# Judging's one-hots from eight tensor-scalar compares, and keep and neg flags loaded apart

### Which function is being tuned?

```python
e_feat = jnp.concatenate([x[rol], x[col], edge_attr], axis=-1)
h = jax.nn.relu(e_feat @ W1 + b1)
v = h @ W2 + b2
x_cand = jax.ops.segment_max(v, col, num_segments=num_nodes)
return jnp.maximum(x_cand, x[:, -v.shape[-1]:])
```

### Which lines change?

`make_hot` compares the row of numbers with each of eight scalars, one a partition, in an instruction of its own, where one instruction compared it with a broadcast tile. Keep and neg flags get semaphores and loads of their own: keep waits only for the keep scan, and neg is issued three steps later than before and waits only for the maximum's scan, which now waits for it. The tile `low_id` and the step that filled it are gone.

```diff
-    KEY_STEPS, KEY_PARTS = 10, 6
+    KEY_STEPS, KEY_PARTS = 9, 6
-    low_id = sb("low_id", [P, LOW, 2], f16)
...
-            def load_flags(it, b):
+            def load_flags(it, b, tile, of_edges, used, signal):
                 freed = awaited(sp, it * RING + (2 * b + 2 - RING))
                 sp.wait_ge(begun, 1)
-                await_count(sp, held, freed)
-                await_count(sp, topped, freed)
-                first = it * RING * CHUNK + 2 * b * CHUNK
-                for flags, kept in ((keep, D.keep), (neg, D.neg)):
-                    of_each = kept[stretch(first, (GROUPS - 1) * QUARTER + 2 * CHUNK)]
-                    of_each = bass.AP(of_each.tensor, of_each.offset, [[QUARTER, GROUPS], [0, FEAT], [1, 2 * CHUNK]])
-                    sp.dma_start(flags[:, 2 * b:2 * b + 2].rearrange("p s c -> p (s c)"), of_each).then_inc(flagged[b], 16)
+                await_count(sp, used, freed)
+                of_each = of_edges[stretch(it * RING * CHUNK + 2 * b * CHUNK, (GROUPS - 1) * QUARTER + 2 * CHUNK)]
+                of_each = bass.AP(of_each.tensor, of_each.offset, [[QUARTER, GROUPS], [0, FEAT], [1, 2 * CHUNK]])
+                sp.dma_start(tile[:, 2 * b:2 * b + 2].rearrange("p s c -> p (s c)"), of_each).then_inc(signal[b], 16)
+
+            def load_keep(it, b):
+                load_flags(it, b, keep, D.keep, held, kept_loaded)
+
+            def load_neg(it, b):
+                load_flags(it, b, neg, D.neg, topped, neg_loaded)
 
             def one(it, u):
                 load(it, u)
                 if brings_row(it, u):
                     load_row(it, u)
                 if u % 2 == 0:
-                    load_flags(it, u // 2)
+                    load_keep(it, u // 2)
+                if u % 2 and not (isinstance(it, int) and it * RING + u < 3):
+                    load_neg(*((it, 0) if u == 3 else (it - 1, 1)))
...
             over_steps(sp, one)
+            load_neg(TURNS - 1, 1)
...
-                dve.wait_ge(flagged[u // 2], it * 32 + 32)
+                dve.wait_ge(kept_loaded[u // 2], it * 16 + 16)
...
             def make_hot(it, u):
-                many = PICKED_LANES * P // 2
-                nc.vector.tensor_tensor(low_hot[:, u % 2].rearrange("p k (e t) -> p k e t", t=2),
-                                        low_row[:, u].rearrange("p (e t) -> p e t", t=2).unsqueeze(1).to_broadcast([P, LOW, many, 2]),
-                                        low_id[:].unsqueeze(2).to_broadcast([P, LOW, many, 2]), ALU.is_equal).then_inc(hotted, 1)
+                for k in range(LOW):
+                    last = nc.vector.tensor_scalar(low_hot[:, u % 2, k, :], low_row[:, u], S.node_id[:, k:k + 1], None, ALU.is_equal)
+                last.then_inc(hotted, 1)
 
             def top(it, u):
                 here = it * RING + u
                 dve.wait_ge(sent, here + 1)
+                dve.wait_ge(neg_loaded[u // 2], it * 16 + 16)
```

More of the change, by code:

```diff
@@ L1605, in judge_edges @@
     loaded = [sem(f"judge_edges{u}_loaded") for u in range(RING)]
-    flagged = [sem(f"judge_flags{b}_loaded") for b in range(2)]
+    kept_loaded = [sem(f"judge_keep{b}_loaded") for b in range(2)]
+    neg_loaded = [sem(f"judge_neg{b}_loaded") for b in range(2)]
     src_turned, edges_turned, spaced, held = (sem(f"judge_{what}") for what in (
@@ L1908, in _ @@
             link(nc.vector.tensor_copy(src_high[:], src_high_i[:].rearrange("p k l -> p (k l)")))
-            link(nc.vector.tensor_copy(low_id[:], S.node_id[:, 0:LOW].unsqueeze(2).to_broadcast([P, LOW, 2])))
             x_part = [S.split[:, :, c, :] for c in range(SPLITS)]
```

### What did one profiled run look like?

The page is one execution under the profiler, slowest core; times in us unless marked ns, Lnnn a source line. Parts: engine busy times, 40 slices in busy tenths (PEclk is TensorE's granted clock), DMA queues, the critical chain, the costliest instruction groups (busy, mean ns, idle before and its releaser), DMA issues. The chain is left out here.

```text
span 11635.2 us, 296734 instructions
## 1 busy us (share of the span) xinstructions
PE 9339.7 (80%) x116348; PEld 7314.3 (63%) x116348; DVE 8396.3 (72%) x10166; ACT 5081.8 (44%) x9306; POOL 7155.9 (62%) x6749
## 2 busy tenths in 40 slices
PE   3666666666666655999996999999999993999999
PEld 3555655565556545999994444444444441999998
DVE  5777777777777766878785666666666665787878
ACT  2555555555555544666662111111111110666666
POOL 6777777777777762313277777777777776131313
PEclk8555555555555557999998999999999996999999
DMA  6333333333333336999994222222222221999998
GB/s 111 101 106 108 108 108 109 107 110 104 110 106 110 110 87 229 367 352 365 347 359 141 78 79 76 76 78 79 76 75 78 78 77 55 364 348 352 348 351 319
DMA packets 952476, 1961.25 MB, mean 169 GB/s; under 512 B 311655, under 2 KB 550205, under 8 KB 951989
## 3 DMA queue, kind: packets, MB, share of 16 engines
q1 hardware_dynamic: 591353, 1680.11, 39.2%
q0 software_dynamic: 217344, 176.00, 8.4%
q10 hardware_dynamic: 143676, 103.81, 2.9%
HBM read 1581.02 MB, written 381.53 MB: 169 GB/s over the span
## 5 line engine op out<-in xcount | busy, mean ns | idle before, releaser
L208 POOL DMA_INDIRECT edge_rows<-table,edge_list x3136 | 2989.8, 953 | 1038.4 <-issue 995.5
L1700 POOL DMA_INDIRECT judge_edges_src_rows<-table,judge_ring x2560 | 2690.1, 1051 | 780.1 <-issue 778.9
L759 PE MATMUL attend_and_count_counts<-attend_and_count_hot_hi,attend_and_count_hot_lo 128*128 128x98 bf16 x15680 | 1568.5, 279 | 1103.4 <-DVE attend_and_count_hot_lo L786 773.0
L1542 POOL DMA_INDIRECT x_sb<-slot_sums,last_slot x588 | 929.3, 1580 | 2413.1 <-DMA slot_sums<-propagate_norm_whole 1244.7
L1809 PE MATMUL judge_edges_p_pick<-split,judge_edges_low_hot 128*128 128x384 bf16 (+1 forms) x13824 | 2327.1, 330 | 7.3 <-DVE judge_edges_src_rows L1867 4.4
L759 PEld LDWEIGHTS attend_and_count_counts<-attend_and_count_hot_hi,attend_and_count_hot_lo 128*128 128x128 bf16 x15680 | 1204.9, 132 | 1469.1 <-issue 743.6
L1809 PEld LDWEIGHTS judge_edges_p_pick<-split,judge_edges_low_hot 128*128 128x128 bf16 x13824 | 1337.2, 98 | 1095.4 <-issue 124.6
L886 ACT CAST attend_and_count_stage<-attend_and_count_counts 128x392 uint8<-128x392 f32 x3920 | 1567.5, 517 | 158.7 <-PE attend_and_count_counts L759 158.4
L786 DVE TENSOR_TENSOR attend_and_count_hot_hi<-attend_and_count_p_ramp,attend_and_count_key_hi 128x3136 bf16<-128x3136 bf16 x490 | 872.3, 1780 | 855.3 <-ACT attend_and_count_key_lo L855 855.0
L1278 PE MATMUL propagate_norm_p_dense<-split,propagate_norm_part 128*128 128x96 bf16 x24304 | 1098.1, 207 | 214.4 <-ACT propagate_norm_part L1170 190.8
L1278 PE MATMUL propagate_mean_p_dense<-split,propagate_mean_part 128*128 128x96 bf16 x24304 | 1090.5, 207 | 213.2 <-ACT propagate_mean_part L1170 192.6
(11 more groups left out here) (300 smaller groups left out, 14002.8 us busy)
## 6 DMA issues: line engine op xcount, KB each, us to landing
propagate_mean_raw<-matrix SPq DMA_DIRECT2D x372, 1568.0 KB
propagate_norm_raw<-matrix SPq DMA_DIRECT2D x372, 1568.0 KB
matrix<-attend_and_count_stage SPq DMA_DIRECT2D x245, 784.0 KB
scan<-attend_and_count_out SPq DMA_DIRECT2D x196, 272.0 KB
edge_rows<-table,edge_list POOLq DMA_INDIRECT x3136
inject<-attend_and_count_zeros SPq DMA_DIRECT2D x49, 1024.0 KB
judge_edges_dst_rows<-inject SPq DMA_DIRECT2D x195, 256.0 KB
judge_edges_attr_rows<-in_edge_attr_dram SPq DMA_DIRECT2D x195, 256.0 KB
```

Of the source, the lines that this page charges most:

```text
L208: nc.gpsimd.indirect_dma_start(out=S.edge_rows[:, u, g, j, :], out_offset=None, in_=D.table0[:, :], in_offset=rows_of(S.edge_list[:, u, g, ...
L759: last = nc.tensor.matmul(counts[:, bank, NH * k:NH * k + NH], hot_lo[:, u, slot, :], hot_hi[:, u, slot, :], start=True, stop=True)
L1542: nc.gpsimd.indirect_dma_start(out=S.x[:, h, :], out_offset=None, in_=D.slot_sums[0:j * BLOCK, :], in_offset=rows_of(S.last_slot[:, h:h + ...
L1700: nc.gpsimd.indirect_dma_start(out=src_rows[:, u, lane, :], out_offset=None, in_=D.table2[:, :], in_offset=rows_of(ring[:, u, lane:lane + ...
```

### What were the times without the change?

| what | us |
|---|---|
| time, median of 3 runs | 11665.94 (11652.18 to 11671.17) |
| time of the profiled execution | 11637.21 |
| span of the profiled execution | 11635.2 |
| VectorE busy in the whole span | 8396.3 (72%) |
| TensorE busy in the whole span (matmuls) | 9339.7 (80%) |
| GpSimd busy in the whole span | 7155.9 (62%) |
| starts of the picking matmuls in three successive steps of judging, on the timeline | 8014.72, 8035.59, 8051.40 |

### Faster or slower?

Change in run time: -1.4%.

The changed kernel takes 11495.08 us (median of 4 runs, 11489.28 to 11507.46) against 11662.92 us (11652.18 to 11671.17): a ratio of 0.9858 with a 95% interval of 0.9841 to 0.9875, or 168 us less. The profiled execution of the changed kernel took 11507.46 us with a span of 11505.5 us.

What follows compares the result with a forecast made beforehand. The prediction took GpSimd's gathers to bound judging. Compare loss falling from 1.1 to 0.3 us, less 0.2 us given back at the keep scan, saves 0.6 us in 196 steps, about 120 us: 11545 us, range 11465 to 11630 us.

Steps and rivals of the forecast that it cites:

- GpSimd sets the pace of judging: In judging, GpSimd's 2,472 gathers bind: it waited only 0.9 us for other engines, and 13 gathers make a 17.6 us step.
- The one long compare holds the gathers up for 1.1 us a step: In judging, a gather begun inside VectorE's 1.71 us compare is held past its end, costing 1.1 us a step.
- eight short ones would cost 0.3 us: In judging, GpSimd gets in between the eight tensor-scalar compares, so their loss is 0.3 us a step instead of 1.1.
- give back 0.2 us a step: In judging, the keep scan, now never late, meets gathers more often; 0.2 us a step is allowed for that.
- The sum of 0.6 us a step: Net gain in judging from shorter gathers: 0.6 us in each of 196 steps, about 120 us.
- Loading keep and neg apart moves the end by almost nothing: VectorE's 671 us of waiting for flags in judging is slack; separate loads remove most of it, barely moving the end.
- TensorE would not bind: In judging, TensorE's undisturbed step of 15.8 us stays below the forecast step of 17.0 us.
- The feared case: In judging, the eight compares act as one 2.2 us hold, costing 0.5 us more a step, ending at about 11770 us.

### Why was the prediction right, and where it missed?

The kernel became 168 us faster, 11495 us, where about 120 us and 11545 us (11465 to 11630) were forecast. The main cause is that gathers on GpSimd are no longer held up while VectorE makes the one-hots. The loss beside the compares, which is the time by which gathers there exceed the median of 0.944 us, fell from 1.04 to 0.09 us a step, over 196 steps some 186 us; with the one long compare put back into the changed kernel it took 11683.9 us, and all of the gain was gone. With the compares changed and the flags loaded together as before, the kernel took 11536.7 us, 121 us less than before; the flags apart added the rest.

- **GpSimd sets the pace of judging.** Right. In the kernel before and in the changed one it had no wait for another engine worth naming, a median gather stayed at 944 ns, and the busy time of the 2,560 gathers fell by 150.1 us, where judging shortened by 151.8 us.
- **The one long compare holds the gathers up for 1.1 us a step; eight short ones would cost 0.3 us.** The first figure was right (1.04 us). The second was too large and is the main error of size: it measured 0.09 us. That short tensor-scalar instructions let GpSimd in between, and each holds it up for only a part of its own length, was the right mechanism: 138 of 141 delayed gathers ended 0.81 to 0.83 us after the 0.31 us compare in which they had begun, and did not wait for the later ones. With one long tensor-scalar compare in place of the eight the loss was 0.44 us and the time 11536.4 us; with eight compares of two tensors, 0.56 us and 11580.9 us. So it took both: short instructions, and no second tensor. Why eight short compares of two tensors sometimes acted as one is open.
- **The keep scan, no longer late for its flags, would meet gathers more often and give back 0.2 us a step.** The size was right: 0.37 us became 0.53 us. The reason holds only in part, so some of the hit is luck. In the kernel before, a scan that came late for its flags cost GpSimd 0.16 us and one that did not 0.57 us. But with the compares changed alone the late ones cost more, 0.43 us against 0.23, and with one long tensor-scalar compare and the flags apart, where none is late, the mean was 0.33 us. What counts is where in the scan a gather begins: up to 0.1 us into it none was held, later ones ended 0.75 us after it.
- **The sum of 0.6 us a step.** It measured 17.64 - 16.86 = 0.78 us, 153 us over 196 steps. The difference is the over-sized 0.3 us of the short compares, which was 0.09; the other two terms were off by 0.06 and 0.04 us.
- **Loading keep and neg apart moves the end by almost nothing, since VectorE's wait for flags is slack.** This step failed. By itself the change of the flags, beside the one long compare, made the kernel slower, by 26 us (ratio 1.0027, 1.0016 to 1.0037): the loss beside the keep scan rose from 0.37 to 0.57 us a step. The 0.2 us given back in the sum, 39 us in all, had allowed for that. It had nothing for the other side: beside the new compares the same change is worth 42 us, as with the compares changed and the flags still loaded together the kernel took 11536.7 us. There the wait for flags delayed the turning of rows that GpSimd waits for, and it stood idle in 33 places; at the end of judging the rest took 59.1 us after the last gather, where it took 20.6 us in the changed kernel, while the gathers themselves took as long in both (3317.2 and 3319.9 us). The wait was slack beside the old pace of GpSimd and was none beside the new one. The prediction counted the slack before the speed-up and did not count it again after.
- **TensorE would not bind.** Right: a step measured 16.86 us, and TensorE's matmuls on the turned rows still waited for them 98 times in the changed kernel's judging, 185.3 us in all.
- **The feared case, that the eight act as one hold.** It did not come with tensor-scalar compares. With eight compares of two tensors it did, in 56 of 170 steps.

That GpSimd gets in between two instructions was read, in the kernel before, from a gather that began at 10268.83 us together with a tensor-scalar instruction of 1.42 us. It ended at 10270.37 us, although a second such instruction had begun 0.20 us earlier and ran on for 1.19 us more:

```profile
10270.17 1.39 DVE L1181 TENSOR_SCALAR propagate_norm_part<-propagate_norm_raw 128x4736 uint16<-128x4736 uint16 x1
```

The Trainium skill, "SBUF — State Buffer", section "SBUF: two separate sides", says that VectorE and GpSimd share one pair of ports under an exclusive lock, and that GpSimd cannot write the descriptors of its DMAs while VectorE runs an instruction in a two-port mode. No run shows the mode of an instruction, but the trace agrees in that gathers beside the long tensor-scalar compare were held up and ended 0.12 or 0.81 us after it. For a VectorE instruction with two SBUF inputs the Trainium skill, in the same section of that page, has the lock work only against a GpSimd instruction that reads SBUF. The trace agrees for the gathers, whose row numbers come from the SBUF tile `judge_ring`: those that began inside the long compare of two tensors ended 0.81 to 0.83 us after it. The Trainium skill, on that page in the section "A bandwidth-pool intuition that's wrong (but worth ruling out)", gives "DVE-end + ~115 ns" as the time until which such a DMA is blocked; the 0.12 us agrees with that, the 0.81 us is a second case.

### What carries over to other kernels?

Where GpSimd issues the DMAs that set the pace, look for gathers longer than the median and at what VectorE ran beside them; a longer VectorE instruction sequence can be the faster one if it lets GpSimd in between, and eight tensor-scalar instructions of 384 elements did so here in nearly every step. A wait that is slack beside the present bottleneck has to be counted again at the pace after the change: half-way fixes here gave 121 us and minus 26 us, both together 168 us.

### What did the hardware show that was not expected?

- Whether a gather is held up depends on where in it the VectorE instruction falls. Beside the one long tensor-scalar compare, gathers that had begun 0.1 to 0.5 us ahead of it ended 0.11 to 0.13 us after it, and those that began 0.1 us or more into it ended 0.81 to 0.83 us after it. Beside the long compare of two tensors, gathers that had begun 0.1 us or more ahead of it kept their 0.94 us, and those that began inside it ended 0.81 to 0.83 us after it.
- The scan with the neg flags, which reads its second operand from PSUM, held nothing up: of 146 gathers in the changed kernel that began 0.1 to 0.9 us into one, the longest took 0.95 us. The keep scan of the same length (1.28 us), with both operands in SBUF, held all 159 that began so: they ended 0.75 to 0.76 us after it. No run changes that operand alone, so it is not shown that the operand in PSUM is the reason.
- The loss of one instruction moved that of another. The keep scan cost 0.33 to 0.57 us a step in kernels in which it was the same instruction, by the place at which gathers met it: one that began in its first 0.1 us kept its 0.94 us, one that began just after lost up to 0.97 us. With the flags apart and the one long compare, every one of 162 scans met a gather between 0.3 and 0.6 us into it.
